# Softmax sums turned on TensorE and inverted as 128x16 numbers in an attention block

**Profiler page.** One profiled execution on the slowest core, in us unless ns is written; L12 is line 12 of the kernel. 1 busy time (PEld: TensorE's weight loads), 2 busy tenths in 40 slices (PEclk: granted clock), 3 DMA queues, 4 the chain that ended last, 5 costly groups with the idle time before them and its releaser, 6 DMA issues.

```text
span 3443.1 us, 58785 instructions
## 1 busy us (share of the span) xinstructions
PE 3061.1 (89%) x21664; PEld 1166.0 (34%) x21664; DVE 2675.1 (78%) x4326; ACT 1762.3 (51%) x3411; POOL 1714.1 (50%) x1257
## 2 busy tenths in 40 slices
PE   3799999899989899899998999999888998999895
PEld 1333333334342433424333242433324333242221
DVE  4686777896768788897877878798886878878577
ACT  3416565656645554665544555565544555455451
POOL 2404444563536465473644636465562655636354
PEclk8769999999999999999999999999999999999897
DMA  5302120312031210313113031311203112021022
GB/s 204 98 21 52 31 55 27 83 34 73 13 100 38 72 50 23 93 41 82 38 53 88 25 91 32 81 46 44 77 31 106 44 38 72 26 75 44 24 91 71
DMA packets 180872, 205.25 MB, mean 60 GB/s; under 512 B 21460, under 2 KB 137428, under 8 KB 179428
## 3 DMA queue, kind: packets, MB, share of 16 engines
q1 hardware_dynamic: 180584, 201.50, 20.3%
HBM read 114.09 MB, written 36.50 MB: 44 GB/s over the span
## 4 chain that ended last, share of the span: by engine, by line
PE 44%; DVE 27%; issue 11%; ACT 5%; DVEq 5%; POOLq 3%; POOL 2%; DMA 2%; SPq 1%; ACTq 0%
DVE mpart L872 12%; PE ring L1112 10%; PE ps_out L1162 9%; PE ps_scores L1148 7%; PE ps_den L1179 4%; PE ps_scores L1086 4%; PE ps_den L1185 3%; DVE wk L916 3%; PE ring L1134 3%; DVE dsum L888 2%; ACT xw L660 2%; DVE half L849 2%; DVE wk L914 2%; DVEq L842 2%; DVE x L962 2%
## 5 line engine op out<-in xcount | busy, mean ns | idle before, releaser
L712 ACT ACTIVATE prob<-ps_scores 128x512 f32<-128x512 f32 (+3 forms) x2560 | 1270.1, 538 | 1141.4 <-PE ps_scores L1151 576.2
L872 DVE TENSOR_REDUCE mpart<-ring 128x1 f32<-128x512 f32 (+3 forms) x2560 | 1401.5, 600 | 303.3 <-PE ring L1115 153.3
L510 POOL TENSOR_TENSOR psum<-prob 128x1024 f32<-128x1024 f32 x360 | 868.3, 2433 | 319.0 <-PE ps_den L1179 160.2
L1112 PE MATMUL ring<-qk 96*128 96x512 f16 (+3 forms) x2560 | 894.6, 370 | 127.2 <-DVE mpart L872 115.7
L1148 PE MATMUL ps_scores<-qk 98*128 98x512 f16 (+3 forms) x2560 | 884.4, 359 | 96.5 <-DVE v L854 49.5
L1162 PE MATMUL ps_out<-prob,v 128*32 128x512 f32 (+3 forms) x5120 | 617.5, 555 | 0.0
L1112 PEld LDWEIGHTS ring<-qk 96*128 96x128 f16 x2560 | 240.8, 99 | 982.0 <-DVE mpart L872 713.9
L496 POOL TENSOR_TENSOR xw<-xw,turn 128x512 f32<-128x512 f32 x128 | 203.4, 1589 | 596.4 <-ACT xr L662 553.4
L1148 PEld LDWEIGHTS ps_scores<-qk 98*128 98x128 f16 x2560 | 250.7, 100 | 408.6 <-ACT prob L712 199.8
L1086 PE MATMUL ps_scores<-hT,wg 128*128 128x512 f16 x1536 | 345.1, 381 | 3.5 <-POOL hT L501 3.5
L660 ACT ACTIVATE xw<-ps_scores,bqk 64x512 f32<-64x512 f32 x256 | 175.2, 684 | 300.7 <-PE ps_scores L1086 165.1
(11 more groups left out here) (121 smaller groups left out, 2454.1 us busy)
## 6 DMA issues: line engine op xcount, KB each, us to landing
qk<-half SPq DMA_DIRECT2D x384, 128.0 KB, 3.2
turn<-in_rope_dram SPq DMA_DIRECT2D x64, 512.0 KB, 4.3
xs<-in_L_attn_x_dram SPq DMA_DIRECT2D x124, 256.0 KB, 2.8
attn_out_T<-ot SPq DMA_DIRECT2D x63, 256.0 KB, 2.1
otin<-attn_out_T SPq DMA_DIRECT2D x30, 512.0 KB, 4.7
out_dram<-x SPq DMA_DIRECT2D x60, 256.0 KB, 2.1
wg<-w_qkv_halves SPq DMA_DIRECT2D x16, 768.0 KB, 5.4
qk<-in_L_wmod_dram SPq DMA_DIRECT2D x1, 6144.0 KB, 27.1
```

The costliest lines, as they stand in the source:

```text
L510: pool.tensor_tensor(psum2[:, p], prob[:, s % 3, p], prob[:, (s + 1) % 3, p], ALU.add).then_inc(pair_sum, 1)
L712: act.activation(prob[:, s % 3, p, h % 2, 0:w], ps_scores[(HG * s + h) % NBK][:, 0:w], ACT.Exp, scale=SCALE).then_inc(exp_done, 1)
L872: dve.tensor_reduce(mpart[:, h, qt, kc:kc + 1], ring[n % NBK][:, 0:w], AX.X, ALU.max).then_inc(ring_free, 1)
L1112: mm = pe.matmul(ring[n % NBK][:, 0:w], qk[0:R, G % 2, 0, h, qt * P:(qt + 1) * P], qk[0:R, G % 2, 1, h, kc * QC:kc * QC + w], start=True, ...
```

**Timings so far.**

| | us |
|---|---|
| median of three runs (3442.83 to 3448.5) | 3443.67 |
| the profiled execution's own time | 3444.86 |
| its span in the profile | 3443.1 |
| TensorE (PE) busy | 3061.1 (89%) |
| VectorE (DVE) busy | 2675.1 (78%) |
| ScalarE (ACT) busy | 1762.3 (51%) |
| GpSimd (POOL) busy | 1714.1 (50%) |

**Task.**

```python
h = _layernorm(x, axis=-1) * (1 + ca) + sa
qkv = h @ W_qkv + b_qkv                       # 16 heads, q and k turned by rope
att = jnp.einsum('bhqd,bhkd->bhqk', q, k) / jnp.sqrt(jnp.float32(HS))
att = jax.nn.softmax(jnp.where(causal, att, -1e9), axis=-1)
y = jnp.einsum('bhqk,bhkd->bhqd', att, v)     # heads put side by side
x = x + ga * (y @ W_proj + b_proj)
h = _layernorm(x, axis=-1) * (1 + cb) + sb
x = x + gb * ffn(h)                           # with the inputs given: a layer norm of its own, scaled and shifted
```

**Modification.** At the end of a chunk TensorE turns the four 128x128 blocks of `dsum` into a ring bank, where each head's sum now lies 32 times along a row. VectorE inverts one of each 32, 128x16 numbers in one instruction. ScalarE spreads these to 128x512 again (`wide`), TensorE turns them back into a ring bank, and VectorE multiplies that bank into `osum`; GpSimd has no product left, and keeps the subtraction. Each chunk so takes two more uses of the ring, `vector_load` has the new instructions in place of the reciprocals, and the stages stand in other steps. The counting of ring uses is rewritten to one running number; the last chunk of all stays as it was, and it is not in the turned scheme.

```diff
-    FAST = {"leave": 0, 0: 1, 1: 1, 2: 2, 3: 2, "norm": 2, "high": 3, "low": 4, "store": 5}
-    LATE = {0: 2, 1: 2, 2: 3, 3: 3, "norm": 3, "high": 4, "low": 4, "store": 5}
-    SLOW = {"leave": 0, 0: 1, 1: 2, 2: 3, 3: 4, "norm": 4, "high": 5, "low": 6, "store": 7}
+    FAST = {"leave": 0, "columns": 1, "wide": 1, "back": 2, "high": 3, "low": 4, "store": 5}
+    LATE = {"columns": 1, "wide": 2, "back": 3, "high": 4, "low": 5, "store": 6}
+    SLOW = {"leave": 0, "columns": 1, "wide": 2, "back": 3, "high": 4, "low": 5, "store": 6}
...
-        load = 2.4 * sum(leaving(s, part, False) is not None for part in range(TPC))
+        load = 0.5 * (leaving(s, "columns", False) is not None) + 1.2 * (leaving(s, "back", False) is not None)
...
-            def out_norm(G, cq):
-                pool.wait_ge(recip_done, TPC * (NC_ * G + cq + 1))
-                pool.tensor_tensor(osum[:], osum[:], dsum[:], ALU.mult).then_inc(out_normed, 1)
-
...
+            def widen(G, cq):
+                act.wait_ge(ring_free, freed[columns[G, cq]])
+                act.copy(wide[:].rearrange("p j (h r) -> p (j h) r", r=HS),
+                         inverse[:].rearrange("p (n o) -> p n o", o=1).to_broadcast([P, TPC * HG, HS])).then_inc(inv_wide, 1)
+
             def out_high(G, cq):
-                act.wait_ge(out_normed, NC_ * G + cq + 1)
+                act.wait_ge(ring_free, freed[backs[G, cq]])
...
-            def out_reciprocal(G, cq, part):
-
-                dve.wait_ge(sums_left, NC_ * G + cq + 1)
-                cols = slice(part * P, (part + 1) * P)
-                dve.reciprocal(dsum[:, cols], dsum[:, cols]).then_inc(recip_done, 1)
...
+            def out_inverse(use):
+
+                dve.wait_ge(ring_full, use + 1)
+                dve.reciprocal(inverse[:], ring[use % NBK][:, :].rearrange("p (n r) -> p n r", r=HS)[:, :, 0]).then_inc(
+                    ring_free, 1)
+
+            def out_normed(use):
+
+                dve.wait_ge(ring_full, use + 1)
+                dve.tensor_tensor(osum[:], osum[:], ring[use % NBK][:, :], ALU.mult).then_inc(ring_free, 1)
...
-                        out_parts(G, g, s, (0, 2), first, bool(own))
...
-                        out_parts(G, g, s, (1, 3), first, bool(own))
                         for u, h in units[3:]:
-                            unit_max(h, u, base + n, bank0 + n)
+                            unit_max(h, u, n)
+                            n += 1
+                        if turning(b, g, s, "columns"):
+                            out_inverse(n)
+                            n += 1
+                        if turning(b, g, s, "back"):
+                            out_normed(n)
                             n += 1
...
+            def turn_sums(G, cq, use):
+                pe.wait_ge(sums_left, NC_ * G + cq + 1)
+                bank_free(use)
+                for j in range(TPC):
+                    mm = pe.transpose(ring[use % NBK][:, j * P:(j + 1) * P], dsum[:, j * P:(j + 1) * P], ident[:])
+                mm.then_inc(ring_full, 1)
+
+            def turn_inverses(G, cq, use):
+                pe.wait_ge(inv_wide, NC_ * G + cq + 1)
+                bank_free(use)
+                for j in range(TPC):
+                    mm = pe.transpose(ring[use % NBK][:, j * P:(j + 1) * P], wide[:, j, :], ident[:])
+                mm.then_inc(ring_full, 1)
...
                                 n += 1
+                        if s < NS and turning(b, g, s, "columns"):
+                            turn_sums(*turning(b, g, s, "columns"), n)
+                            n += 1
+                        if s < NS and turning(b, g, s, "back"):
+                            turn_inverses(*turning(b, g, s, "back"), n)
+                            n += 1
                         if s in tail or s in own:
```

More of the change, by code:

```diff
@@ L129, in unit_plan @@
         return plan
-    RING = NG * NS * HG + 2 * NT
     ot_d = nc.dram_tensor("attn_out_T", (B, P, NG, 2, T), F16, kind="Internal").ap()
@@ L164, in adaln_block_kernel @@
         dsum = sb("dsum", [P, QC], F32)
+        inverse = sb("inverse", [P, TPC * HG], F32)
+        wide = sb("wide", [P, TPC, P], F32)
         ot16 = sb("ot16", [P, 2, QC], F16)
@@ L247, in adaln_block_kernel @@
             sem(n) for n in ("scores_done", "exp_done", "prob_used", "pair_sum", "pair_used"))
-        sums_left, recip_done, out_normed, out_hi, out_split, end_split = (
-            sem(n) for n in ("sums_left", "recip_done", "out_normed", "out_hi", "out_split", "end_split"))
+        sums_left, inv_wide, out_hi, out_split, end_split = (
+            sem(n) for n in ("sums_left", "inv_wide", "out_hi", "out_split", "end_split"))
         tail_x_bias, tail_x1_sum, tail_stats1, tail_rstd1, tail_x1_shift, tail_stats2, tail_rstd2, tail_done = (
@@ L260, in job_base, with turning @@
             return NT // 2 if isinstance(b, int) and b == 0 else NT * b
[L262 to L270, removed]
+        def turning(b, g, s, stage):
+            cq = leaving(s, stage, b == B - 1 and g == NG - 1)
+            if cq is None or (cq == NC_ - 1 and g == 0 and b == 0):
+                return None
+            return NG * b + g - (cq == NC_ - 1), cq
+        freed_by, columns, backs = ["dve"] * (NS * HG), {}, {}
+        for b in range(B):
+            for g in range(NG):
+                last = b == B - 1
+                tail, head, own = tail_at(g, b == 0, last), head_at(g, last), own_at(g, last)
+                plan = unit_plan(tail, head)
+                for s in range(NS):
+                    freed_by += ["dve"] * (0 if last and g == NG - 1 else len(plan[s]))
+                    if turning(b, g, s, "columns"):
+                        columns[turning(b, g, s, "columns")] = len(freed_by)
+                        freed_by += ["dve"]
+                    if turning(b, g, s, "back"):
+                        backs[turning(b, g, s, "back")] = len(freed_by)
+                        freed_by += ["dve"]
+                    freed_by += ["dve"] * ((s in tail) + (s in own)) + ["dve"] * (s in head)
+        freed_by += ["dve"] * TPC
+        counts = {"dve": 0, "act": 0}
+        freed = []
+        for who in freed_by:
+            counts[who] += 1
+            freed.append(counts[who])
         assert NC_ == 4 and NBK == 3
@@ L277, in batches @@
         def batches(body):
-            for b in range(B - 1):
-                body(b, first=b == 0, last=False)
-            return body(B - 1, first=False, last=True)
+            n = NS * HG
+            for b in range(B):
+                n = body(b, b == 0, b == B - 1, n)
+            return n
         block = ctx.enter_context(nc.Block())
@@ L397, in end_attention, with body @@
                     ot_ld[t // 2 % 2], 16)
-            def body(b, first, last):
+            def body(b, first, last, n):
                 for g in range(NG):
@@ L537, in tail_stage @@
                     pool.drain()
-                    pool.wait_ge(ring_free, use + 1)
+                    pool.wait_ge(ring_free, freed[use])
                     pool.wait_ge(out_dma[i], 16 * (NT // 2 * b + t // 2))
@@ L572, in _, with body @@
             pool.drain().then_inc(scale_rows, 1)
-            def body(b, first, last):
+            def body(b, first, last, n):
                 jobs = job_base(b)
-                n = 0
-                bank0 = ring_first(b)
                 for g in range(NG):
@@ L591, in body @@
                             n += len(plan[s])
+                        n += (turning(b, g, s, "columns") is not None) + (turning(b, g, s, "back") is not None)
                         if s in tail:
-                            uses[tail[s]] = ring_base(b) + n
+                            uses[tail[s]] = n
                         n += (s in tail) + (s in head) + (s in own)
@@ L613, in body @@
                             head_low(b + 1, head[s - 1])
[L614 to L617, removed]
+                        if turning(b, g, s, "low"):
+                            out_low(*turning(b, g, s, "low"))
+                return n
             batches(body)
@@ L719, in body @@
                             leave(G, out)
-                        out = leaving(s, "high", bool(own))
-                        if out is not None and not (out == NC_ - 1 and g == 0 and first):
-                            out_high(G - (out == NC_ - 1), out)
+                        if turning(b, g, s, "wide"):
+                            widen(*turning(b, g, s, "wide"))
+                        if turning(b, g, s, "high"):
+                            out_high(*turning(b, g, s, "high"))
                     leave(G, NC_ - 1)
@@ L815, in _, with head_evac @@
             dve.drain()
-            def head_evac(b, t, use, n):
+            def head_evac(b, t, use):
                 if t == 0:
@@ L825, in head_evac @@
                 h32 = x1[:, t % 2, :].rearrange("p (k q) -> p k q", k=KC)
-                src = ring[n % NBK][:, :].rearrange("p (k q) -> p k q", k=KC)
```

(92 more changed lines are left out.)

**Effect.** The edit cost 1.2% of the run time.

| | us |
|---|---|
| before, median of 4 runs | 3444.53 |
| changed, median of 4 runs (3485.42 to 3490.03) | 3489.89 |
| ratio, with its 95% interval | 1.0121 (1.0109 to 1.0133) |

The account below looks back on a forecast made before the run. Outside qkv, TensorE and VectorE take turns setting the end through three ring banks. Reciprocals' 69 us, less 18 us new VectorE work and 30 us transposes, leave about 20 us, plus 3 to 5: 3420 us, range 3380 to 3465.

Parts of the forecast that it names:

- Its term for ScalarE: On ScalarE, one more copy for each chunk, about 0.6 us, said to fit into its idle half.
- The strongest way to a slower kernel: Transposes wait in TensorE's order, 0.5 us for each of 126 sets, about 3480 us; slower by over 0.2%: 0.25.
- Its own terms, 54 and 63 us more and 69 us less: In the slower case: 54 us of transposes, 63 us of their waits, against 69 us gained from reciprocals.
- VectorE's gain: Removed reciprocals give about 69 us on the chain; new VectorE work gives back 18 us of its 56 us.
- The price of the transposes: On TensorE, two sets of four for each of 63 chunks, 54 us in all, 30 us of it on the path.
- The new spread of units: `unit_plan` spreads the units more evenly: 3 to 5 us together with shorter VectorE instructions in the tail.
- the lighter GpSimd: GpSimd without its 63 products shortens some VectorE instructions of the tail: 3 to 5 us together with the unit spread.
- the prediction's 24 us: Whole forecast gain: about 20 us from VectorE less transposes, and 3 to 5 us more, to 3420 us.

**Why the prediction was wrong.**

The forecast was 3420 us and faster, and the changed kernel took 3489.89 us against 3444.53 us.

**The main cause: one subtraction of GpSimd, put one step later, came to stand where ScalarE waits for it.** The kernel runs 40 steps for each group, and GpSimd's subtraction, which takes what is left over of a finished chunk, is one of the stages that follow a chunk. The change's new table of stages moved the subtraction for a group's last chunk from step 3 of the next group to step 4. ScalarE ends step 4 with the copy of the next chunk's sums, and that copy waits for this subtraction. GpSimd, in its order, first waited for VectorE's statistics. In the trace of the changed kernel ScalarE stood so 12 times, 46.3 us, and TensorE waited 66.7 us for exponentials where it had waited 18.3 us. Each of the 12 made a stop of TensorE of 4.19 to 4.70 us, behind which the granted clock was half or close to it (0.50 to 0.54 over 3 us). With the subtraction one step earlier and all else of the change kept, the kernel took 3422.35 us, 66 us less. The kernel before, with nothing of the change but this subtraction and the store behind it one step later, took 3496.62 us, 50 us more than before. The 66 us are more than the 46 us of waits, and the clock can hold the rest: the mean granted clock goes from 0.938 to 0.949 without the wait, some 84 us less at half clock. At half clock a step of one 512-column matmul took twice its time (0.43 against 0.22 us), so these can be worth at most 42 us. No run separates the clock's part from that of the waits, and why the same step was worth 66 us in one kernel and 50 us in the other stays open.

**The step that failed is the list of what the change moves.** The prediction counted the instructions that the change takes away and adds, and put the stages' new places at nothing, without a reason; they cost 66 us. Its term for ScalarE was one more copy "of about 0.6 us, which fits into its idle half"; the copy took 0.609 us and did fit, but a share of idle time says nothing of what an engine must wait for in its order. The table of steps was in the diff, and so was the wait of the copy of the sums in the kernel's code. Both together show that the last chunk's subtraction and the next chunk's copy had come into the same step.

**The other side was looked for in the wrong place.** The strongest way to a slower kernel was said to be that the transposes wait for banks and for the widened numbers, 63 us, giving 3480 us. Its own terms, 54 and 63 us more and 69 us less, add up to 48 us more and about 3492 us. The time came out near both, for another reason. TensorE waited 8.5 us for banks ahead of the first transposes and 0.8 us ahead of the second.

**VectorE's gain was right.** The prediction took about a third of VectorE's time to be on the path, 69 us of reciprocals less 18 us for what is new, 51 us. The kernel before with its reciprocals cut to 16 numbers each, which takes 170 us from VectorE and adds nothing, was 52 us faster. The new reciprocal took 0.253 us (estimated 0.2), and the product from the ring 0.678 us (taken as 0.69). VectorE became 188 us lighter and not 161 us: the prediction counted the old reciprocals at the 0.86 us that two of them take on the chain, 217 us in all, and their busy time is 234.9 us.

**The price of the transposes was right within the noise.** It was put at 30 us, a little over half of 54 us. 114 sets of four transposes put into the kernel with the short reciprocals, 49 us of work, cost 33 us; for the change's 126 sets that is an estimated 36 us, with 27 to 45 us open. A run with three of four transposes left out was no faster (3424.83 against 3422.35 us), with a lower clock and longer waits for VectorE, so this term is known less well than the others.

**The new spread of units was mis-sized.** It was put at 3 to 5 us together with the lighter GpSimd. With the units spread as before, the kernel with the early subtraction took 3436.61 us instead of 3422.35 us, so the spread alone is worth 14 us (8 to 21 us). What the lighter GpSimd gave wasn't tried. The four VectorE instructions of the tail's layer norms that the prediction may have meant (`wk` and `x`, written by SCALAR_TENSOR_TENSOR on 128x512 numbers) took 300.2 us before and 276.1 us in the kernel with the early subtraction, but no run shows whether GpSimd is the reason, nor what it is worth.

The measured terms, 52 us from VectorE, 36 us for the transposes and 14 us from the spread, give 30 us, and the change without its misplaced subtraction gained 25 us; the two agree within the noise of the terms. That the prediction's 24 us came so close to 25 us is in part luck: the transposes cost some 6 us more than their term and the spread gave some 10 us more. What broke the forecast was a wait that no term of it held.

**What to carry to other kernels.**

When a change moves stages to other steps, list for each moved stage who waits for it and in which step that wait now stands; two engines that meet in one step where they were a step apart can turn an idle helper into the bound of the kernel. Move one such stage by itself, back in the new kernel and forward in the old one, before judging the change it came with: here one number in a table was worth 66 us and hid a gain of 25 us. An engine that is half idle is no buffer if it takes its work in order and the bounding engine waits for the next thing in its queue.

**What the runs showed of the hardware.**

A stop of TensorE slows what comes behind it. Behind one of 4.19 us the granted clock was 0.50 for six microseconds, and behind another, of 4.70 us, scores of 512 columns followed one another by 0.85 us with a unit of the same width between (0.43 us for each), as the changed kernel's timeline shows:

```profile
1648.52 2.09 ACT L727 ACTIVATE prob<-ps_scores 128x512 f32<-128x512 f32 x4
1649.19 0.61 PE L1189 MATMUL ps_scores<-qk 98*128 98x512 f16 x1 [4.70 <-ACT prob L727]
...
1653.28 0.63 PE L1189 MATMUL ps_scores<-qk 98*128 98x512 f16 x1
...
1653.70 0.63 PE L1139 MATMUL ring<-qk 96*128 96x512 f16 x1
...
1654.13 0.63 PE L1189 MATMUL ps_scores<-qk 98*128 98x512 f16 x1
```

At the full clock the same pair, 1436.26 to 1436.70 us in the same trace, took 0.44 us. The Trainium skill's "TensorE: Matmul & The Clock Gate", section "Loop structure matters more than you think", says that whether matmuls stay warm is decided by the loop nest, and that a long wait for DMA between them lets the engine go cold. These traces agree for a wait made by other engines' order: behind each of the 12 stops the clock was 0.50 to 0.54 over 3 us, and the mean clock was 0.944 before, 0.938 with the change, 0.949 with the subtraction moved back, and 0.934 in the kernel before with the subtraction moved late.

VectorE's reciprocal grew with the numbers in each partition, from 0.238 us for 16 of them to 0.938 us for 128, which is about 6 ns for each further one ((938 - 238) / 112). Read from a ring bank and not from SBUF, 16 numbers took 0.253 us. The line of the kernel before with its reciprocals cut short:

```profile
L888 DVE RECIPROCAL dsum<-dsum 128x16 f32<-128x16 f32 x252 | 58.5, 238 | 21.3 <-ACT osum L737 20.2
```

Four float32 transposes of 128x128 took 0.43 us of TensorE's order at the full clock: in the kernel before they start at 707.48 us and the next matmul at 707.91 us.
